# Self attention written out group by group, with the turned maxima in the ring of the maxima's banks

## What was changed

All 16 groups are written out, on every engine, with constants for all wait counts. The turned maxima get a place in the ring of three banks, between the third and the fourth fill that follow the combined maxima; fills and turns share one count of places and the two semaphores of the ring. The two waits that the borrowed scores bank needed are gone, and the turn moves from after the values of unit 4 to just before fill 3.

```diff
-def run_groups(eng, group):
-    with eng.Fori(0, B - 1) as b:
-        for g in range(NG):
-            group(b, g, NG)
-    for g in range(NG):
-        group(B - 1, g, NG - 1 - g)
...
-        self.TURN_UNIT = LATE + 2
-        self.TURN_AFTER = sum(len(by_slot[3 * LATE + x]) for x in range(2))
+        self.TURN_AFTER = NMAX
+        self.ALL_FILLS = NGRP * (NF + 1)
...
+    def fill_place(self, b, g, f):
+        n = b * NG + g
+        return n * self.NF + f + max(0, n - 1) + (1 if n and f >= self.TURN_AFTER else 0)
+    def turn_place(self, b, g):
+        n = b * NG + g
+        return self.ALL_FILLS - 1 if n == NGRP - 1 else (n + 1) * self.NF + self.TURN_AFTER + n
...
     def fill_max(self, pe, b, g, f):
-        if f >= NMAX or not first:
-            pe.wait_ge(self.max_taken, b * (NG * NF) + (g * NF + f - NMAX + 1))
+        at_bank = self.fill_place(b, g, f)
+        if at_bank >= self.NMAX:
+            pe.wait_ge(self.max_taken, at_bank - self.NMAX + 1)
...
+    def turned_max(self, b, g):
+        return self.mx_ps[0:HG * T // P, self.turn_place(b, g) % self.NMAX, 0:P]
-    def turn_max(self, pe, b, g, turned_max):
+    def turn_max(self, pe, b, g):
         pe.wait_ge(self.row_max_done, b * NG + (g + 1))
+        pe.wait_ge(self.max_taken, self.turn_place(b, g) - self.NMAX + 1)
-                     ).then_inc(self.turned, 1)
+                     ).then_inc(self.max_mm, 1)
...
-            def self_scores_of(b, g, u, x, after=0):
+            def self_scores_of(b, g, u, x):
-                if u == TURN_UNIT + 1 and x == 1 and after:
-                    pe.wait_ge(guard_self_done, b * NG + (g + 2))
...
                             self_values(b, g, u)
-                            if u == LATE and after:
-                                pe.wait_ge(self_exp, b * (NG * 2 * NU) + (g * 2 * NU + 2 * TURN_UNIT + 4))
-                                att.turn_max(pe, *ahead(b, g, 1), turned_max)
...
                         for k, f in by_slot[3 * u + x]:
+                            if k == 2 and f == TURN_AFTER and after >= 1:
+                                att.turn_max(pe, *ahead(b, g, 1))
                             if after >= k:
                                 att.fill_max(pe, *ahead(b, g, k), f)
...
-            run_groups(pe, group)
+            every_group(group)
```

More of the change, by code:

```diff
@@ L149, in project @@
     UP_TO = [0 if n < FIRST_WITH else len(FILLS) * (n - FIRST_WITH + 1) // (N - FIRST_WITH) for n in range(N)]
-    TURN_AT = att.NF + att.NMAX
+    TURN_AT = att.NF + att.TURN_AFTER
     with ExitStack() as ctx:
@@ L181, in project @@
         t_ps = m.ps("t_ps", [P, TH])
-        turned_max = t_ps[0:HG * T // P, 0:P]
         mx_ps = att.mx_ps
@@ L329, in _ @@
                     if k == TURN_AT:
-                        att.turn_max(pe, 0, 0, turned_max)
+                        att.turn_max(pe, 0, 0)
                     att.fill_max(pe, 0, *FILLS[k])
@@ L456, in maxima @@
                     if k == TURN_AT:
-                        att.split(dve, 0, 0, turned_max)
+                        att.split(dve, 0, 0)
                     att.maximum(dve, 0, *FILLS[k])
@@ L616, in __init__ @@
         self.row_max_done = m.sem("row_max_done")
-        self.turned = m.sem("turned")
         self.guard_high = m.sem("guard_high")
-        self.guard_done = m.sem("guard_done")
         self.q_stored = [m.sem(f"q_stored{u}") for u in range(2)]
@@ L636, in load @@
                      ).then_inc(self.loaded[g], 16)
+    def fill_place(self, b, g, f):
[4 more added lines that the diff above has]
+        return self.ALL_FILLS - 1 if n == NGRP - 1 else (n + 1) * self.NF + self.TURN_AFTER + n
     def load_guard(self, sp, b, g):
-        sp.wait_ge(self.guard_done, b * NG + (g + 1))
+        sp.wait_ge(self.max_taken, self.turn_place(b, g) + 1)
         for s in range(2):
@@ L645, in fill_max @@
     def fill_max(self, pe, b, g, f):
-        NF, NMAX = self.NF, self.NMAX
-        first = isinstance(b, int) and b == 0 and g == 0
+        at_bank = self.fill_place(b, g, f)
         if f == 0:
             pe.wait_ge(self.loaded[g], b * self.N_LOADS + self.N_LOADS)
-        if f >= NMAX or not first:
-            pe.wait_ge(self.max_taken, b * (NG * NF) + (g * NF + f - NMAX + 1))
+        if at_bank >= self.NMAX:
+            pe.wait_ge(self.max_taken, at_bank - self.NMAX + 1)
         for h, c, k0, w, _, _, at in self.fills[f]:
-            mm = pe.matmul(self.mx_ps[:, f % NMAX, at:at + w], self.q_aug[0:ROWS, g, h, c * P:(c + 1) * P],
+            mm = pe.matmul(self.mx_ps[:, at_bank % self.NMAX, at:at + w], self.q_aug[0:ROWS, g, h, c * P:(c + 1) * P],
                            self.k_aug[0:ROWS, g, k0:k0 + w], start=True, stop=True)
         mm.then_inc(self.max_mm, 1)
-    def turn_max(self, pe, b, g, turned_max):
+    def turned_max(self, b, g):
+        return self.mx_ps[0:HG * T // P, self.turn_place(b, g) % self.NMAX, 0:P]
+    def turn_max(self, pe, b, g):
         pe.wait_ge(self.row_max_done, b * NG + (g + 1))
-        pe.transpose(turned_max, self.row_max[:, :, :].rearrange("p h c -> p (h c)"), self.ident[:, :]
-                     ).then_inc(self.turned, 1)
+        pe.wait_ge(self.max_taken, self.turn_place(b, g) - self.NMAX + 1)
+        pe.transpose(self.turned_max(b, g), self.row_max[:, :, :].rearrange("p h c -> p (h c)"), self.ident[:, :]
+                     ).then_inc(self.max_mm, 1)
     def maximum(self, dve, b, g, f):
-        nc, NF = self.nc, self.NF
-        dve.wait_ge(self.max_mm, b * (NG * NF) + (g * NF + f + 1))
+        nc = self.nc
+        at_bank = self.fill_place(b, g, f)
+        dve.wait_ge(self.max_mm, at_bank + 1)
         if self.fills[f][0][4]:
@@ L668, in maximum @@
         for k, (h, c, k0, w, diag, col, at) in enumerate(self.fills[f]):
-            scores_in = self.mx_ps[:, f % self.NMAX, at:at + w]
+            scores_in = self.mx_ps[:, at_bank % self.NMAX, at:at + w]
             if diag:
                 last = nc.vector.tensor_tensor_reduce(
-                    self.unused[:, f % self.NMAX, at:at + w], scores_in, self.mask[:, TH - w:TH], 1.0, -3.0e38,
+                    self.unused[:, at_bank % self.NMAX, at:at + w], scores_in, self.mask[:, TH - w:TH], 1.0, -3.0e38,
                     ALU.add, ALU.max, self.part_max[:, h, col:col + 1])
@@ L678, in combine @@
     def combine(self, dve, b, g):
[L679 to L683, removed]
+        nc = self.nc
+        dve.wait_ge(self.max_taken, self.fill_place(b, g, self.NF - 1) + 1)
+        if b * NG + g:
+            dve.wait_ge(self.max_mm, self.turn_place(*ahead(b, g, -1)) + 1)
         nc.vector.tensor_copy(self.row_max[:, :, 0:NT], self.part_max[:, :, 0:NT]).then_inc(self.low_max, 1)
@@ L688, in combine, with split @@
         dve.wait_ge(self.row_max_done, b * NG + (g + 1))
-    def split(self, dve, b, g, turned_max):
+    def split(self, dve, b, g):
         nc = self.nc
-        dve.wait_ge(self.turned, b * NG + (g + 1))
+        turned_max = self.turned_max(b, g)
+        dve.wait_ge(self.max_mm, self.turn_place(b, g) + 1)
         nc.vector.tensor_copy(self.guard[:, 0, :], turned_max).then_inc(self.guard_high, 1)
@@ L695, in split @@
         nc.vector.tensor_tensor(self.guard[:, 1, :], turned_max, self.guard[:, 0, :],
-                                ALU.subtract).then_inc(self.guard_done, 1)
+                                ALU.subtract).then_inc(self.max_taken, 1)
 def scale_of(nc, largest, scale, done):
@@ L710, in attend @@
     NU, NF, EARLY = att.NU, att.NF, att.EARLY
-    LATE, TURN_UNIT, TURN_AFTER = att.LATE, att.TURN_UNIT, att.TURN_AFTER
+    TURN_AFTER = att.TURN_AFTER
     NDIAG = sum(x[3] for x in units)
@@ L715, in attend @@
     NBUF = 4
-    k_self, v_self, guard_self, guard_self_done = att.k_aug, att.v_aug, att.guard_in, att.guard_done
+    k_self, v_self, guard_self = att.k_aug, att.v_aug, att.guard_in
     N = 2 * B
@@ L762, in attend @@
         u_ps = m_.ps("u_ps", [P, TH])
-        turned_max = scores_ps[0:HG * T // P, 1, 1, 0:P]
         st_ps = scores_ps[:, 0]
@@ L1016, in group @@
                 store_self(b, g, 1)
-            run_groups(sp, group)
+            every_group(group)
             store_parts(1)
@@ L1114, in open_bank @@
                 if not last:
-                    pe.wait_ge(att.max_taken, NGRP * NF)
+                    pe.wait_ge(att.max_taken, att.ALL_FILLS)
                 if last:
@@ L1257, in group @@
                             self_values(b, g, u)
-                            if u == LATE and after:
-                                pe.wait_ge(self_exp, b * (NG * 2 * NU) + (g * 2 * NU + 2 * TURN_UNIT + 4))
-                                att.turn_max(pe, *ahead(b, g, 1), turned_max)
                         elif u < NU - 2:
-                            self_scores_of(b, g, u + 2, x, after)
+                            self_scores_of(b, g, u + 2, x)
                         elif after:
@@ L1438, in group @@
                 take_self(b, g, 1)
```

(8 more changed lines are left out.)

## The program it belongs to

```python
scores = jnp.einsum('bhqd,bhkd->bhqk', q, k) / jnp.sqrt(jnp.float32(HD))
scores = jnp.where(causal[None, None], scores, -jnp.inf)
attn = jax.nn.softmax(scores, axis=-1)
ctx = jnp.einsum('bhqk,bhkd->bhqd', attn, v)
...
x = _layernorm(x + _L0_attn_ref(x, ...), axis=-1)
```

## The kernel as it stood

| what | us |
|---|---|
| time, median of 3 runs (range) | 940.08 (937.81 to 945.88) |
| profiled execution: its time, its span | 944.0, 942.3 |
| busy in the span: TensorE, VectorE, ScalarE, GpSimd | 812.8, 725.9, 586.9, 244.9 |
| start of the turn of maxima around the first jump back | 235.32 and 265.81 |
| around the second jump back | 346.37 and 375.53 |
| around the end of the loop | 456.09 and 482.93 |
| busy from 290.6 to 318.1: TensorE, VectorE, ScalarE | 27.20, 24.93, 19.11 |
| weight loads of the scores that waited for the split, 200 to 580 us | 7.0 in 13 waits |

### Profiler output for the unedited kernel

The page is one execution under the profiler, slowest core; times in us unless marked ns, Lnnn a source line. Parts: engine busy times, 40 slices in busy tenths (PEclk is TensorE's granted clock), DMA queues, the critical chain, the costliest instruction groups (busy, mean ns, idle before and its releaser), DMA issues. The chain is left out here.

```text
span 942.3 us, 17651 instructions
## 1 busy us (share of the span) xinstructions
PE 812.8 (86%) x5384; PEld 363.6 (39%) x5384; DVE 725.9 (77%) x2011; ACT 586.9 (62%) x776; POOL 244.9 (26%) x285
## 2 busy tenths in 40 slices
PE   7958559999999998999999888888898788779585
PEld 4623213333333333333333343544454434431253
DVE  2869958989899998999999732576786455879797
ACT  2532325677567666666767667366867545479785
POOL 2000021222121231113212425322332211246076
PEclk9987659999999999999999999798999868979799
DMA  7666254322112222221132225786776773322023
GB/s 247 172 206 182 62 160 120 95 72 68 53 59 83 71 72 73 84 74 53 51 94 69 96 61 135 169 246 193 222 221 180 186 205 118 106 87 68 0 79 101
DMA packets 83536, 110.50 MB, mean 117 GB/s; under 512 B 26861, under 2 KB 57970, under 8 KB 80370
## 3 DMA queue, kind: packets, MB, share of 16 engines
q1 hardware_dynamic: 81522, 109.07, 39.0%
q10 hardware_dynamic: 1920, 0.25, 0.2%
HBM read 66.12 MB, written 42.40 MB: 115 GB/s over the span
## 5 line engine op out<-in xcount | busy, mean ns | idle before, releaser
L1328 ACT ACTIVATE tl_probs<-tl_scores_ps 128x1024 f32<-128x1024 f32 (+1 forms) x320 | 283.3, 939 | 158.2 <-PE tl_scores_ps L1089 158.2
L671 DVE CUSTOM_DVE_ANT_0 sa_unused<-sa_mx_ps,sa_mask 128x512 bf16<-128x512 f32 (+3 forms) x512 | 222.4, 486 | 29.9 <-PE sa_mx_ps L654 24.0
L654 PE MATMUL sa_mx_ps<-sa_k_aug,sa_q_aug 96*128 96x512 bf16 (+3 forms) x768 | 215.2, 342 | 23.8 <-DVE sa_part_max L671 11.9
L1089 PE MATMUL tl_scores_ps<-sa_q_aug,sa_k_aug 98*128 98x512 bf16 (+3 forms) x768 | 174.8, 331 | 15.8 <-SPq L851 6.2
L675 DVE TENSOR_REDUCE sa_part_max<-sa_mx_ps 128x1 f32<-128x512 f32 x256 | 164.0, 683 | 21.7 <-PE sa_mx_ps L654 20.1
L1534 POOL TENSOR_SCALAR_AFFINE_SELECT tl_probs<-tl_probs 128x512 f32<-128x512 f32 x128 | 79.6, 634 | 319.3 <-ACT tl_probs L1328 319.2
L1105 PE MATMUL tl_u_ps<-tl_probs,sa_v_aug 128*32 128x512 f32 (+3 forms) x1536 | 158.5, 501 | 1.4 <-POOL tl_probs L1534 1.1
L654 PEld LDWEIGHTS sa_mx_ps<-sa_k_aug,sa_q_aug 96*128 96x128 bf16 x768 | 67.7, 98 | 174.0 <-DVE sa_part_max L671 80.1
L1381 ACT ACTIVATE tl_probs<-tl_scores_ps 77x1024 f32<-77x1024 f32 x64 | 64.8, 1013 | 51.8 <-PE tl_scores_ps L1170 51.8
L1089 PEld LDWEIGHTS tl_scores_ps<-sa_q_aug,sa_k_aug 98*128 98x128 bf16 x768 | 66.1, 99 | 70.5 <-issue 17.6
L1638 DVE TENSOR_REDUCE tl_row_max<-tl_scores_ps 128x4 f32<-128x308 f32 x128 | 54.5, 465 | 13.8 <-PE tl_scores_ps L1154 13.7
(11 more groups left out here) (172 smaller groups left out, 1056.8 us busy)
## 6 DMA issues: line engine op xcount, KB each, us to landing
u_self<-tl_u_sb SPq DMA_DIRECT2D x32, 256.0 KB, 2.8
u_cross<-tl_u_sb SPq DMA_DIRECT2D x30, 256.0 KB, 5.3
q_parts<-pj_parts SPq DMA_DIRECT2D x8, 768.0 KB, 3.8
sa_q_aug<-q_parts SPq DMA_DIRECT2D x16, 384.0 KB
xq_parts<-tl_parts SPq DMA_DIRECT2D x8, 768.0 KB, 6.6
sa_q_aug<-xq_parts SPq DMA_DIRECT2D x16, 384.0 KB, 5.9
pj_xT<-in_xT SPq DMA_DIRECT2D x8, 512.0 KB, 5.5
sa_q_aug<-q_parts SPq DMA_DIRECT2D x16, 256.0 KB
```

Of the source, the lines that this page charges most:

```text
L654: mm = pe.matmul(self.mx_ps[:, f % NMAX, at:at + w], self.q_aug[0:ROWS, g, h, c * P:(c + 1) * P], self.k_aug[0:ROWS, g, k0:k0 + w], start= ...
L671: last = nc.vector.tensor_tensor_reduce(self.unused[:, f % self.NMAX, at:at + w], scores_in, self.mask[:, TH - w:TH], 1.0, -3.0e38, ALU.ad ...
L1089: mm = pe.matmul(scores_ps[:, x, y, at:at + w], k_self[0:ROWS + 2, g, kb * P:(kb + 1) * P], q_self[0:ROWS + 2, g, 2 * x + y, half * TH + q ...
L1328: nc.scalar.activation(probs[:, (g * NU + u) % NBUF, 2 * x:2 * x + 2, 0:w], scores_ps[:, x, :, 0:w], ACT.Exp, scale=QK_SCALE).then_inc(sel ...
```

## Timing with the edit

New time over old: 0.9902, so faster.

| | before | after |
|---|---|---|
| time, median of 12 runs each (range) | 940.92 (934.90 to 946.19) | 931.62 (927.44 to 939.36) |
| profiled execution: its span | 942.3 | 925.7 |
| first turn inside attention to the last of the fifteen | 152.94 to 538.39: 385.45 | 152.93 to 528.96: 376.03 |
| last turn to the end of the span | 403.9 | 396.7 |

The ratio of the times is 0.9902 (95% interval 0.9877 to 0.9928). Some executions are slow whatever the kernel; ratios leave these out and medians do not, so a ratio here need not be the quotient of two medians. A difference of the measured size is found between the first and the last turn: 385.45 - 376.03 = 9.42 us.

A forecast was written before the change was run, and what follows sets the result against it. TensorE was taken to set the pace in self attention, with VectorE close behind. From 940.1 us, 5.9 for the loop and 5 for the turn were subtracted, giving about 929 us, between 923 and 936.

The forecast's parts named there:

- the turn in the ring: Self attention's turn: both waits of the borrowed scores bank go, some 0.4 us over 15 turns, 6 at most, counted as 5.
- The step on the jumps: Self attention's loop: TensorE's stalls of 1.94 and 2.23 us at two jumps back go when written out, saving 5.9 us.
- the usual pace: Self attention's four already written-out groups: 26.73 us from turn to turn, so straight code should bring no new fetch stall.
- The way to the other side: Fills after each turn: the lent bank stalls them some 0.7 us in 15 groups, 10 us, ending at about 944 us.

The follow-up runs named there:

- second pair of profiles: Written-out kernel with the old turn and the changed kernel, both run again on one chip: 936.62 and 935.03 us, ratios 0.9923 and 0.9906 to the kernel before.

## Looking back

### Why the prediction was right

**The main cause is the loop.** I forecast that writing out the loop would save the stalls of TensorE at the two jumps back, 5.9 us, and that the turn in the ring would save 5 more, together 929 us. The time was 931.62 against 940.92 us: 0.98% faster, just inside the outcome "within 1%" that I gave 0.35, and not the "over 1%" that I gave 0.62. With all engines written out and the turn left as it was, the kernel was compared with the kernel before twice, with ratios of 0.9969 (0.9933 to 1.0005) and 0.9923 (0.9894 to 0.9953): the times show that the loop costs something, and the traces how much. In the trace the stretch from the first to the last turn fell from 385.45 to 377.89 us by writing out, and to 376.03 us with the turn in the ring as well. So 7.6 of the 9.4 us are the loop's. That the sum came within 3 us is partly luck: the loop gave 1.7 us more than I forecast and the turn 3.1 us less.

**The step on the jumps held.** Around the two jumps the turns were 30.49 and 29.16 us apart, against the 26.86 that I took as usual, which is 3.63 + 2.30 = 5.9 us; written out, no such distance is left. With one jump instead of two, one stall was left, at the jump (2.10 us), and the end of the loop showed none. The stall is not TensorE's alone: with TensorE alone written out, VectorE stood still for 2.36 and 2.46 us at its own jumps, TensorE waited 1.66 and 1.76 us for it, and the time was 942.32 us, ratio 1.0007 (0.9973 to 1.0040). Between the first and the last turn 1.36 us were gained, where writing out all engines gained 7.56.

**A term was left out, 1.3 us.** I took the already written-out groups, 26.73 us apart, as "the usual pace" of 26.86. They were in fact faster than the loop's own: with everything written out the turns were 26.73 or 26.74 us apart but for the first and the last two distances, against 26.85 on average in the loop's undisturbed groups; 0.12 us over eleven distances is 1.3 us. Writing out TensorE alone left them at 26.78 to 26.93, so it comes from the loop on the other engines. Three of the loop's distances are 26.92 us, and in each VectorE stood idle for 0.41 or 0.42 us at the same place of the body with nothing shown that it waited for; with everything written out one such stop was left, of 0.22 us. What its loop does there was not isolated.

**The turn was mis-sized: 5 us forecast, about 2 measured.** I counted 0.4 us of waits at each turn, for the exponentials and for VectorE's split. What these waits cost was nearly right: in the stretch around a turn, from one batch of value matmuls to the next, TensorE lost 0.29 us before the turn and 0.08 us at the score bank, 0.37 us where I said 0.4. The error was the 1 us in all that I allowed for the bank that the turn now holds. The three fills behind the turn took 0.75 us instead of 0.53, as the last waits for VectorE's split, and the turn itself takes 0.21 us instead of 0.12 till the next matmul; that puts back 0.31 us. The stretch fell from 3.34 to 3.28 us and the distance of turns from 26.73 to 26.68: 0.05 us over the twelve inner distances is 0.6 us. The rest of the turn's 1.9 us sits in the first and last distances (28.18 to 27.82 and 28.78 to 27.93 us), and there mostly in two waits that the prediction had not named: TensorE's for the first guard's DMA fell from 1.26 to 0.95 us, and its wait at the last turn for VectorE's combined maxima from 1.99 to 1.28 us (in the second pair of profiles from 1.49 to 0.39 and from 1.97 to 1.35). Why they became shorter was not isolated.

**The way to the other side was real but small.** I named as the strongest risk that the lent bank stalls the fills by 0.7 us in each group. It does so by 0.22 us. When VectorE freed the bank one operation earlier, at the price of one operation more, these 0.22 us went, the next stretch grew by 0.32, and the turns were 26.78 us apart: with three banks between them, TensorE and VectorE are so close in load (27.20 and 24.93 us busy of 27.5 in the kernel before) that work added to VectorE showed in a later fill.

### What to carry to other kernels

Here a jump back stalled both TensorE and VectorE, by 1.9 to 2.5 us each, so look for idle time put down to "issue" at regular places in the trace, and write the loop out on all engines that feed each other through a short ring: on TensorE alone it gave 1.4 us by the trace, on all five engines 7.6. Whether TensorE and VectorE would have been enough was not run. Count what a lent buffer costs at the place where it comes free: a wait of 0.37 us was removed, and 0.31 us came back at the next use of the ring. When a gain is near 1%, distances between recurring instructions settle what medians with intervals of 0.3% can't.

### What was unexpected of the hardware

- **Straight code was fetched in fewer packets than the loop.** The instruction queues in the stretch from 126 to 530 us, in the kernel before, with TensorE alone written out, and with all engines written out:

```profile
q8 instruction: 29, 0.48, 0.5%
q14 instruction: 24, 0.20, 0.2%
```

```profile
q8 instruction: 22, 0.36, 0.4%
q14 instruction: 24, 0.20, 0.1%
```

```profile
q8 instruction: 22, 0.36, 0.4%
q14 instruction: 19, 0.16, 0.1%
```

  The first queue's count fell when TensorE alone was written out, the second's only with the other engines. With the loop, which runs one body of four groups three times, the stretch took 29 packets on the first queue where straight code took 22, and 24 against 19 on the second. Part of that may be the loop's register instructions (the whole profile has 17651 instructions before and 15904 with all engines written out). But a body kept between rounds would have needed fewer packets than straight code, not more. The Trainium skill, page "Runtime: NRT & Kernel Launch", section "Instruction fetch mechanics", says that a taken branch to code outside the pages held makes the engine wait for a fetch by DMA; the idle time of 1.94 to 2.46 us at the jumps and these packets agree with it, though no run here shows the fetch as the thing waited for.

- **The clock fell after one of two like stops.** The windows of the kernel before after its first and second jump (the columns: stretch, length, busy time of the five engines with their counts, TensorE's granted clock, share and GB/s of the DMA):

```profile
252.00:256.00 4.00, 4.00 (x18) 1.03 (x16) 2.69 (x9) 0.95 (x3) 0.64 (x1) 0.57 0.37 104
362.50:366.50 4.00, 3.98 (x26) 1.70 (x26) 3.18 (x12) 2.02 (x4) 0.63 (x1) 1.00 0.40 99
```

  TensorE had stood still for 1.94 us before the first, and eight value matmuls then took 1.94 us instead of 1.07, mostly at the lower level of 1.2 GHz; after 2.23 us at the second it kept 2.4 GHz. The distances over the two jumps differ by 1.33 us. With one jump, after the first batch, the clock fell as well (0.57 from 253 to 257 us). What decided it stays open.

- **A sum of 16 columns took 2.36 us.** Before the last turn, in the kernel before, VectorE and GpSimd ended together:

```profile
535.85 2.36 POOL L563 TENSOR_TENSOR residual<-residual,tl_sbo 128x1024 f32<-128x1024 f32 x1
535.88 2.36 DVE L685 TENSOR_TENSOR sa_row_max<-sa_part_max 128x16 f32<-128x16 f32 x1
```

  Otherwise it takes 0.17 us. TensorE waited 1.39 us for it; in the changed kernel it was a copy that took 1.58 us beside the same GpSimd operation, and the wait 1.28 us. The Trainium skill, page "SBUF — State Buffer", section "SBUF: two separate sides", describes a pair of ports that VectorE and GpSimd lock against each other for a whole instruction, among others when VectorE has two inputs in SBUF, as this sum has; these rows agree.
